# Moving scatters, routing, layer-norm factors and a projection within a one-core attention and mixture-of-experts kernel

## What was changed

It has five parts.

- `sort_rows(8)` to `sort_rows(15)` all stand in step 28 on GpSimd; before they stood two tiles a step in steps 28 to 31, and step 29 begins with the normalisation of tiles 24 to 27.
- The last group's routing (tiles 24 to 31) is dealt out to three steps rather than two. The new step 40 stands in front of unit 9; `ranks` stays in front of unit 10 and `slot_op` in front of unit 11.
- The factors of the second normalisation are made once for the 16 tiles of the first batch, and as before in fours for the second (`SETS`). All of ScalarE's scaling and SP's results stand behind the last unit.
- `YIN` is 16, and the gathers of the first batch wait for neither the TensorE nor VectorE. VectorE combines tile k - 26 in unit k as before.
- On the TensorE, A4 stands ahead of `output` and `values(s, 0)` rather than behind them.

A4 moved ahead of the output and the values. The diff, cut to its core:

```diff
-XIN, YOUT, YIN = 6, 8, 8
+XIN, YOUT, YIN = 6, 8, 16
+SETS = [(0, TPS)] + [(t, t + 4) for t in range(TPS, NT, 4)]
+CB_TILE, CB_SET = 4, 12
+def combined_before(t):
+    return CB_TILE * t + CB_SET * sum(b <= t for a, b in SETS)
+def set_of(t):
+    return next(i for i, (a, b) in enumerate(SETS) if a <= t < b)
...
     else:
-        RT_AT.update({s_: (m_, (0, 2), (2, 9), (9, 18)), s_ + 1: (m_, (18, 21), (21, 21), (21, 21))})
-        RANK_AT[s_ + 1] = m_
-        SLOT_AT[s_ + 2] = m_
+        last_ = m_ == NT // RT_TILES - 1
+        RT_AT.update({s_: (m_, (0, 2), (2, 5), (5, 9)), s_ + 1: (m_, (9, 12), (12, 15), (15, 18)),
+                      s_ + 2: (m_, (18, 21), (21, 21), (21, 21))} if last_ else
+                     {s_: (m_, (0, 2), (2, 9), (9, 18)), s_ + 1: (m_, (18, 21), (21, 21), (21, 21))})
+        RANK_AT[s_ + 1 + last_] = m_
+        SLOT_AT[s_ + 2 + last_] = m_
...
-        yin = probs[:, 2:4].rearrange("p g k c -> p (g k c)").rearrange("p (t k d) -> p t k d", k=2, d=D)
+        yin = probs[:, 2:6].rearrange("p g k c -> p (g k c)").rearrange("p (t k d) -> p t k d", k=2, d=D)
...
-        GATHER = 4
-        MOE_STEPS = {k: NT + i for i, k in enumerate((0, 1, 3, 4, 5, 6, 7, 8, 10, 11))}
+        GATHER = 6
+        MOE_STEPS = {k: NT + i for i, k in enumerate((0, 1, 3, 4, 5, 6, 7, 8, 9, 10, 11))}
...
             for k in range(NU - XIN - 4, NU):
                 rows_made(k)
-            for g in range(4):
-                if UNITS + GATHER + 4 * g + XIN + 6 >= NU:
-                    results_out(0, g)
-            for g in range(4):
-                results_out(1, g)
+            for b in range(NB):
+                for g in range(4):
+                    results_out(b, g)
...
+                if s == 28:
+                    for t in range(8, 16):
+                        sort_rows(t)
                 if ln_group(s) is not None:
                     norm(ln_group(s))
...
-                if 28 <= s < 32:
-                    sort_rows(2 * s - 48)
-                    sort_rows(2 * s - 47)
...
-                if 0 <= k - UNITS - GATHER < TPS:
-                    pool.wait_ge(g_psum, k)
-                    rows_back(k - UNITS - GATHER)
-            for t in range(TPS, NT):
+            for t in range(NT):
                 rows_back(t)
...
+                a_item(s + 2, 4)
                 if has(s - 1):
                     wait(pe, m_evac, max((SMALL[key] for key in SMALL if STEP_OF[key] <= s), default=0))
                     output(s - 1)
                 if has(s):
                     values(s, 0)
-
-                a_item(s + 2, 4)
                 b_item(s, 4)
...
+            def normalised(t):
+                if t in (a for a, b in SETS):
+                    act.wait_ge(cb_ops, combined_before(SETS[set_of(t)][1]))
+                act.activation(tile(t), tile(t), ACT.Identity, bias=nw2[:, 2, t:t + 1],
+                               scale=nw2[:, 1, t:t + 1]).then_inc(n2_done, 1)
...
-                for g in range(4):
-                    if k == UNITS + GATHER + 4 * g + 7:
-                        normalised(0, g)
...
+            for t in range(NT):
+                normalised(t)
...
+                if t + 1 in (b for a, b in SETS):
+                    factors(set_of(t))
...
-                if 0 <= k - UNITS - GATHER - 2 < TPS:
-                    combined(k - UNITS - GATHER - 2)
-            for t in range(NU - UNITS - GATHER - 2, NT):
-                combined(t)
+                if k >= UNITS + GATHER:
+                    combine(k - UNITS - GATHER)
+            for t in range(NU - UNITS - GATHER, NT):
+                combine(t)
```

More of the change, by code:

```diff
@@ L256, in attention_moe @@
         nw = sb("nw", [P, 2, 3, 4])
+        mv2 = sb("mv2", [P, NT, 2])
+        nw2 = sb("nw2", [P, 3, NT])
         x1T = sb("x1T", [P, 8 * P])
@@ L1110, in _ @@
             rows_made(NU - 1)
-            for g in range(4):
-                if UNITS + GATHER + 4 * g + 7 >= NU:
-                    normalised(0, g)
-            for g in range(4):
-                normalised(1, g)
+            for t in range(NT):
+                normalised(t)
         @block.vector
@@ L1374, in hidden, with combine @@
                                   ALU.mult).then_inc(h_done, 1)
-            def combine_op(c, n):
-                a, y, h = (nw[:, c % 2, i, :] for i in range(3))
-                if n < 16:
-                    i, part = n // 4, n % 4
-                    t = 4 * c + i
-                if n < 16 and part == 0:
-                    dve.wait_ge(s_yin[t % YIN], 32 * (t // YIN + 1))
-                if n == 16 and c >= 2:
-                    dve.wait_ge(n2_done, 4 * (c - 1))
-                if n < 16 and part == 0:
-                    wait(dve, cb_ops, c * CB_OPS + n - 1)
-                else:
-                    wait(dve, cb_ops, c * CB_OPS + n)
-                if n < 16:
-                    if part < 2:
-                        op = dve.scalar_tensor_tensor(tile(t), yin[:, t % YIN, part, :], wts[:, t, part:part + 1], tile(t),
+            def combine(t):
+                for n in range(CB_TILE):
+                    if n == 0:
+                        dve.wait_ge(s_yin[t % YIN], 32 * (t // YIN + 1))
+                        wait(dve, cb_ops, combined_before(t) - CB_TILE)
+                    else:
+                        dve.wait_ge(cb_ops, combined_before(t) + n)
+                    if n < 2:
+                        op = dve.scalar_tensor_tensor(tile(t), yin[:, t % YIN, n, :], wts[:, t, n:n + 1], tile(t),
@@ L1409, in combine_op @@
-                op.then_inc(cb_ops, 1)
-            def combined(t):
-                for n in range(4 * (t % 4), 4 * (t % 4) + 4):
-                    combine_op(t // 4, n)
-                if t % 4 == 3:
-                    for n in range(16, CB_OPS):
-                        combine_op(t // 4, n)
+                    elif n == 2:
+                        op = dve.bn_stats(st6[:, t % 4, :], tile(t))
+                    else:
+                        op = dve.bn_aggr(mv2[:, t, :], st6[:, t % 4, :])
@@ new lines, in combine, with factors @@
+                    op.then_inc(cb_ops, 1)
+                if t + 1 in (b for a, b in SETS):
+                    factors(set_of(t))
+            def factors(i):
+                first, last = SETS[i]
+                a, y, h = (nw2[:, j, first:last] for j in range(3))
+                for n in range(CB_SET):
+                    dve.wait_ge(cb_ops, combined_before(last) - CB_SET + n)
+                    if n == 0:
+                        op = dve.tensor_scalar(a, mv2[:, first:last, 1], EPS, None, ALU.add)
+                    elif n == 1:
+                        op = dve.tensor_scalar(y.bitcast(I32), a.bitcast(I32), -0.5, float(RSQRT_SEED), ALU.mult, ALU.add)
+                    elif n == CB_SET - 1:
+                        op = dve.scalar_tensor_tensor(h, mv2[:, first:last, 0], -1.0, y, ALU.mult, ALU.mult)
+                    elif n % 3 == 2:
+                        op = dve.scalar_tensor_tensor(h, y, -0.5, y, ALU.mult, ALU.mult)
+                    elif n % 3 == 0:
+                        op = dve.tensor_tensor(h, h, a, ALU.mult)
+                    else:
+                        op = dve.scalar_tensor_tensor(y, h, 1.5, y, ALU.add, ALU.mult)
+                    op.then_inc(cb_ops, 1)
```

29 lines of the change are left out of this document (2 added, 27 removed).

## The program it belongs to

```python
x = L0_attn_x                                    # (2, 2048, 128)
# attention: 16 query heads and 4 key heads of 8, keys within 128 tokens to either side
Q = (x @ Wq.T).reshape(B, S, HKV, G, HEAD_DIM)
scores = einsum('bskgd,bswkd->bskgw', Q, K_win) * scale     # outside of the sequence: -inf
out = einsum('bskgw,bswkd->bskgd', softmax(scores), V_win).reshape(B, S, 128) @ Wo.T
x = _layernorm(x + out)
# experts
probs = softmax(einsum('BTD,DE->BTE', x, router))
weights, indices = top_k(probs, 2)
full_weights = sum(one_hot(indices) * softmax(weights)[..., None], axis=2)
fuse = silu(einsum('BTD,EDF->BTEF', x, gating)) * einsum('BTD,EDF->BTEF', x, up)
down = einsum('BTEF,EFD->BTED', fuse, W_down)
x = _layernorm(x + einsum('BTED,BTE->BTD', down, full_weights))
```

## The kernel as it stood

| what | value |
|---|---|
| median of 3 runs | 624.75 us (621.59 to 633.08) |
| profiled execution | 629.96 us, span of its instructions 628.2 us |
| mean granted clock of the TensorE in it | 0.854 of full speed |
| TensorE busy | 487.2 us (78%) |
| VectorE busy | 357.1 us (57%) |
| ScalarE busy | 292.3 us (47%) |
| GpSimd busy | 242.0 us (39%) |
| DMA, mean | 71 GB/s |
| chain that ended last | TensorE 44%, issue 14%, VectorE 13%, DMA 11%, GpSimd 10% |

### Its profile

One profiled execution on the slowest core, in us unless ns is written; L12 is line 12 of the kernel. 1 busy time (PEld: TensorE's weight loads), 2 busy tenths in 40 slices (PEclk: granted clock), 3 DMA queues, 4 the chain that ended last, 5 costly groups with the idle time before them and its releaser, 6 DMA issues.

```text
span 628.2 us, 12001 instructions
## 1 busy us (share of the span) xinstructions
PE 487.2 (78%) x3784; PEld 298.1 (47%) x3784; DVE 357.1 (57%) x826; ACT 292.3 (47%) x499; POOL 242.0 (39%) x329
## 2 busy tenths in 40 slices
PE   4598998999988998999898875679697978783000
PEld 3254454545544554544453332359576867673000
DVE  0457776765767766577757554233464345655564
ACT  3037655664665454566544444236554543553112
POOL 2131425533343043165442055066063036542773
PEclk9999997996999787899967689579799998987555
DMA  6450363052243530422400101214122344423222
GB/s 156 62 94 27 68 136 61 23 123 36 48 124 69 103 67 4 77 53 41 80 27 18 48 13 47 60 56 121 48 89 80 93 119 111 115 63 101 67 67 58
DMA packets 79516, 44.82 MB, mean 71 GB/s; under 512 B 40160, under 2 KB 74976, under 8 KB 78688
## 3 DMA queue, kind: packets, MB, share of 16 engines
q1 hardware_dynamic: 72752, 34.71, 24.4%
q0 software_dynamic: 4096, 8.40, 4.8%
q10 hardware_dynamic: 2608, 0.95, 0.7%
HBM read 25.94 MB, written 17.83 MB: 70 GB/s over the span
## 4 chain that ended last, share of the span: by engine, by line
PE 44%; issue 14%; DVE 13%; DMA 11%; POOL 10%; SPq 4%; ACT 3%; POOLq 0%; ACTq 0%; DVEq 0%
PE pV L752 11%; DMA xt<-xT 4%; PE pX L677 4%; PE pX L716 3%; DVE mp L1281 3%; POOL xs L609 3%; PE pX L941 3%; DMA probs<-ys,source 2%; POOL probs L621 2%; PE pX L689 2%; PE pX L921 2%; DVE rden L1329 2%; PE pX L923 2%; PE pM L771 2%; PE pX L922 2%
## 5 line engine op out<-in xcount | busy, mean ns | idle before, releaser
L1015 ACT ACTIVATE probs<-pX 128x1024 f32<-128x1024 f32 x152 | 153.3, 1024 | 92.3 <-PE pX L707 76.5
L1281 DVE TENSOR_REDUCE mp<-pX 128x4 f32<-128x1024 f32 (+4 forms) x128 | 149.9, 1184 | 67.4 <-PE pX L681 49.8
L752 PE MATMUL pV<-probs,vx 128*32 128x512 f32 (+1 forms) x736 | 98.8, 637 | 0.5 <-ACT probs L1013 0.4
L621 POOL DMA_INDIRECT probs<-ys,source x64 | 64.1, 1002 | 75.4 <-issue 55.4
L609 POOL DMA_INDIRECT xs<-xr,slot x64 | 63.5, 992 | 52.5 <-DVE ends L1203 34.6
L716 PE MATMUL pX<-q,kx 50*128 50x512 f32 x248 | 65.5, 524 | 12.9 <-DVE mp L1281 9.6
L677 PE MATMUL pX<-kx,q 48*128 48x512 f32 (+4 forms) x256 | 66.1, 517 | 10.0 <-DMA q<-q_scr 9.7
L1372 DVE TENSOR_TENSOR probs<-probs,pX 128x512 f32<-128x512 f32 x40 | 27.5, 686 | 54.1 <-ACT probs L1072 53.8
L1072 ACT ACTIVATE probs<-pX 128x512 f32<-128x512 f32 x40 | 23.9, 598 | 57.1 <-PE pX L923 57.0
L921 PE MATMUL pX<-we,qh 128*128 x80 | 38.5, 481 | 14.9 <-issue 8.8
L1285 DVE TENSOR_REDUCE mp<-pX 128x16 f32<-128x512 f32 x30 | 20.7, 691 | 51.0 <-PE pX L692 51.0
(11 more groups left out here) (151 smaller groups left out, 824.6 us busy)
## 6 DMA issues: line engine op xcount, KB each, us to landing
q<-q_scr SPq DMA_DIRECT2D x46, 128.0 KB, 4.5
xt<-xs SPq DMA_DIRECT2D x80, 64.0 KB, 1.8
ys<-vx SPq DMA_DIRECT2D x40, 128.0 KB, 2.0
xt<-xT SPq DMA_DIRECT2D x8, 512.0 KB, 6.1
q_scr<-qh SPq DMA_DIRECT2D x32, 64.0 KB
q<-stage SPq DMA_DIRECT2D x128, 2.0 KB
xr<-x SPq DMA_DIRECT2D x8, 256.0 KB, 6.4
raw<-wgu SPq DMA_DIRECT2D x4, 512.0 KB, 6.6
```

The costliest lines, as they stand in the source:

```text
L621: pool.indirect_dma_start(yin[:, t % YIN, k, :], None, ys[b][:, :], bass.IndirectOffsetOnAxis(ap=source[:, t, k:k + 1], axis=0), bounds_ch ...
L752: mm = pe.matmul(pV[row:row + 32, cols], vx[:, chunk, pr, :], src[:, pr, cols], start=n == 0, stop=True, skip_group_check=True)
L1015: act.activation(dst, src[:], ACT.Exp).then_inc(exp_done, 1)
L1281: dve.tensor_reduce(mp[:, t % 2, 0, :, i, :], src[:, :, 0:2 * n].rearrange("p r (c v k) -> p r v c k", v=NV, k=32), AX.XY, ALU.max).then_i ...
```

## Expected

The end was set by the last expert unit's stored rows plus a GpSimd-paced 52 us tail. Terms of 9.3 + 2.3 + 13.7 + 0 + 6 = 31.3 us gave 598.7 from the profiled execution, 593.5 from the median; forecast 596, range 584 to 610.

## On the chip

The kernel now needs 3.3% less time.

The changed kernel takes 603.14 us (median of 4 runs, 598.61 to 607.1), the kernel before 624.65 us on the same chip. The ratio is 0.967 with a 95% interval of 0.957 to 0.977: 21.5 us less, and 7 us more than forecast. The profiled execution took 604.88 us (span 602.7), against 629.96 (628.2) before. An execution counts as slow when it is over 1.5% above the fastest of its kernel; the ratios here leave such executions out, the medians hold them, and the stage averages further down would move by less than 1 us without them.

The account below looks back on a forecast made before the run.

Parts of the forecast that it names:

- Scatters: Between attention and experts: issuing first-batch scatters ahead of the normalisation of tiles 24 to 27 saves 9.3 us (7.8 to 10.8).
- the hole: TensorE idle for 7.77 us between attention and the experts, its loads of expert rows needing all first-batch scatters; forecast to vanish.
- Rival 1: At the experts' start, routing of tiles 16 to 23 or SP's loads hold the TensorE as long: 605 us, chance 0.06.
- Routing: Unit 8: moving nine VectorE operations to unit 9 takes 2.3 us off the TensorE's wait (0 to 5).
- Factors and scaling: Units 29 to 39: first-batch factors made once and scaling at the end save 13.7 us (8 to 15).
- Rival 3: Units with combining: the combine alone keeps them at 4.3 us despite the factors' removal; 608 us, chance 0.08.
- Sixteen tiles: First-batch gathers: 16 unpaced places let them run in one burst; gain 0 us.
- Rival 2: Units 26 to 39: the gather burst takes DMA engines from loads, units cost 3.9 us; 607 us, chance 0.07.
- The first gather: Combining from unit 26 on: its place is unchanged and its first wait for a gather stays.
- Wo: Attention: the fifth A item ahead of output and values fills the wait for attT, 6 us (15 gained to 5 lost).
- Rival 4: Attention: A items waiting for exponentials bring the lower rate into more steps, 3.5 us each; slower, up to 644, chance 0.04.
- The tail: From the last store of expert rows to the end, GpSimd-paced gathers keep it at 52 to 54 us.

Follow-up runs that it names:

- a_yin8: Changed kernel with 8 gathered tiles held instead of 16, still without the TensorE's pace: 606.44 us, ratio 0.980 to the kernel before.
- a_wo_back: Changed kernel with the fifth A item back behind the output and the values: 606.35 us, ratio 0.967 to the kernel before.
- a28_wo_back: Changed kernel with the first tile combined in unit 28 and the fifth A item back behind output and values: 599.51 us, against 596.55 without the latter.
- b_wo_only: Kernel before with only the fifth A item moved ahead of output and values: 627.93 us against 626.09, ratio 0.991.
- the second measurement: Changed kernel timed again with nothing edited: 603.22 us, ratio 0.958 to the kernel before.
- a_factors_in_fours: Changed kernel with the first batch's factors made in fours again, scaling still at the end: 611.35 us.
- a_combine_28: Changed kernel with VectorE's combining of the first tile in unit 28 instead of 26: 597.45 us, ratio 0.968 to the kernel before.

## Afterwards

### Why the prediction was right, and where its sizes were off

The forecast was 596 us (584 to 610); it is 603. The mechanisms were as told, but for a wait that was overlooked at the scatters; the sizes missed in both directions. Each step, with what the runs showed:

- **Scatters, 9.3 forecast, 6.8 measured, below its lower bound of 7.8.** The four profiles with the hole take 19.1 us to unit 0 on average, the ten without it 12.3. Three things lie in this. "The whole hole goes and nothing takes its place" had overlooked the wait for the last exponential, 0.90 us. The hole of 7.77 us was the longest of the four, which have 6.43 to 7.77, 7.0 on average. And the 1.5 us for the lower rate behind the hole came in half of the executions: with the hole the values matmuls take 1.92 us in all four profiles, and without it 1.92 in five, whose stage is 13.1 to 13.2 us, and 1.05 in five, whose stage is 11.4 to 11.5. What decides between the two stays open. Rival 1 falls: routing, which ends at 390.41, and the loads are on time.
- **Routing, 2.3 forecast, 3.3 measured.** Units 8 to 12 take 22.0 us on average in the four profiles without the edit and 18.7 in the ten with it. The wait fell by 2.3 us as worked out; the other 1 us is in unit 9, within the stated bound of 5.
- **Factors and scaling, 13.7 forecast, 12.7 measured.** Units 29 to 39 went from 43.0 us (three profiles) to 31.1: 11.9, against 12.1 forecast. Of it 8.7 us are the factors (39.8 less 31.1) and 3.2 us the scaling. The exit gave 0.75 us instead of 1.65; no run takes it apart, and in before's timeline the scaling of unit 39 (569.62 to 571.27) lies only partly in front of the next copy, whose matmuls end at 570.05. Rival 3, that the combine holds the units at 4.3 us, falls. The one undisturbed unit of 3.1 us in the profile of before was the right price for all ten.
- **Sixteen tiles, 0 forecast, 0 measured.** `a_yin8` has the same stages. Rival 2 falls too: with 32 gathers in one burst beside them, units take 3.1 us, and unit 38, the first behind the burst, takes 3.07. The Trainium skill ("Trainium Kernel Development and Optimization", Key Constraints) says that DMAs issued from SP, ACT and POOL run on the same 16 engines and interleave; no run here shows that this interleaving slows a load, at 73 GB/s over the span.
- **The first gather, 0 forecast.** "Its first wait for a gather stays" holds, and hides a coupling. When the first gather is issued is set by the last stores of the first batch, and these by SP, which paces the loads of two blocks at 2.7 us a unit from the last scatter on. SP's queue in the changed kernel, with the last store of the first batch at 494.40, 3 us ahead of the first gather:

```profile
494.40 0.43 SPq L515 DMA_DIRECT2D ys<-vx  x1
...
495.60 1.44 SPq L511 DMA_DIRECT2D xt<-xs  x2
498.27 1.44 SPq L511 DMA_DIRECT2D xt<-xs  x2
```

  So an execution that is faster in units 12 to 26 waits longer at unit 26: units 12 to 29 take 62.8 to 64.4 us in every kernel that combines from unit 26 on, before and after the change, while units 12 to 27 alone vary from 49.0 to 52.4. That is where the 4.58 us against 2.57 come from, and not from the change. The last scatter stands some 18 us behind unit 12 in all profiles, so what the change gains ahead of unit 12 is kept. Combining two units later takes the wait away: 8 us from unit 12 to 29 with 1 given back behind, 6 to 9 by the medians. That SP sets this pace is read from its timeline and was not tested by changing it.
- **Wo, 6 forecast.** Attention takes 332.0 us on average in the four profiles without the edit (328.8 to 334.0) and 325.8 in the nine with it (322.1 to 330.9): 6.2 us. The mechanism is as told: the wait for attT shrinks from 9.7 to 1.8 us, 7.1 us of shorter waits for exponentials stand in its place, and a plain step at the full rate takes 8.73 us where the same step took 9.54, as two of VectorE's reciprocals show, first before, then now:

```profile
61.07 0.95 DVE L1329 RECIPROCAL rden<-pV 128x128 f32<-128x128 f32 x1
...
70.61 0.95 DVE L1329 RECIPROCAL rden<-pV 128x128 f32<-128x128 f32 x1
```

```profile
63.00 0.95 DVE L1331 RECIPROCAL rden<-pV 128x128 f32<-128x128 f32 x1
...
71.73 0.95 DVE L1331 RECIPROCAL rden<-pV 128x128 f32<-128x128 f32 x1
```

  By the medians of the timed runs it is 3.1 us (`a_wo_back`), 3.0 us (`a28_wo_back`) and −1.8 us (`b_wo_only` against its before), by their ratios 5.6, 7.3 and 5.8 us, each of these uncertain by more than its size. The sign of the edit is shown by the profiles of attention, of which only the highest with the edit (329.5 and 330.9) reach the lowest without it (328.8); its size stays open between 0 and 7 us. Rival 4, more stretches at the lower rate, did not come: of the first 30 periods between reciprocals 8 and 7 are over 12.5 us in the two profiles of before, 7 and 8 in the two of the changed kernel. (By this count 21 periods of before are under 11 us, where the prediction has 18.)
- **The tail**, 51.3 us before and 51.0 after, is as forecast: GpSimd paces it.

The measured stages add up to some 29 us (6.8 + 3.3 + 12.7 + 6.2), the two profiled spans differ by 25.5 (this execution's attention, 330.9 us, shows 0.8 of the 6.2, and its stretch ahead of the first reciprocal is 1.9 us longer), and the medians by 21.5, or 22.9 in the second measurement; by the ratios it is 21 and 26. Of the 31.3 us of the forecast 2.5 are missing at the scatters and 0.9 at the exit, and 1 came on top at the routing. What the medians lack beyond that lies in Wo, whose 6 us are 3 or less there, or in the scatter of executions; these runs don't tell which. Single executions scatter by more than the 7 us by which the forecast missed, so the nearness of the total proves little; the stages carry the proof.

### What to carry to other kernels

Price removed side work by the one unit in the trace that does without it, and undo one part at a time to see its stage. When the last wait at a place goes, list what else the instruction waits for, buffer reuse among it, before calling the hole gone. And where one fixed release (here the first gather) lies on the way, units between what sets it and its first consumer that get faster earn nothing until the consumer is moved behind it: look for a wait that is long where the units ahead of it were fast, and compare it over several executions before calling it grown. A row that one execution shows, as the 1.92 us here, may be the other of two cases in the next.

### What the hardware showed unexpectedly

- The attention stage, with the TensorE's instructions in the same order, took 322 to 331 us in the nine profiles with the fifth edit, and the granted clock varied with it: 0.89 of full speed in the three shortest, 0.86 in the three longest. Behind the hole (6.43 to 7.77 us) the values matmuls ran at the lower of the TensorE's two levels (1.2 and 2.4 GHz) each time, 1.92 us in four profiles of four. Behind the wait of 0.89 to 0.92 us that took its place they did so in five of ten, and ran in 1.05 us in the others. So the shorter wait buys the rate back in about half of the executions.
- A stall of the TensorE costs more than itself in this program: behind those for `ql` it stood another 1.2 to 1.3 us ahead of the first gate-up matmul, in `a_factors_in_fours` (1.32 and 1.21) as in the earlier trace rows (1.18). At that place the kernel loads two addresses into registers, which is the likely reason and was not tested.
- A burst of 32 indirect gathers of 64 KB in 41 us did not slow the units that load and store their rows beside it. In `a_combine_28` the burst begins at 492.22, and unit 28 (from 493.06) takes 2.96 us in it, where units 22 to 27 ahead of it took 2.95 to 2.96. From unit 29 on units take 3.1 us in the changed kernel, within the burst and behind it.
